# An audio tower on one core: gamma, the scan's input and softplus of the middle part rearranged

## The chip, the cores and the metric

The kernel runs on one core of a Trainium2 chip. The metric is the device time of one execution in microseconds. Five engines work side by side, each through its own instruction list in order: TensorE (PE), VectorE (DVE), ScalarE (ACT), GpSimd (POOL) and SyncE (SP), which here only starts transfers. They wait for one another through semaphores.

## The reference

16 sequences of 256 positions and 192 channels go through five parts. `_layernorm` is without gamma and beta.

```
h = tok(x)                      # windowed attention, max-pooled queries: 256 -> 128 positions
h = h + attn(_layernorm(h))     # linear attention; ends with its own layer norm, gamma, beta
h = h + ffn(_layernorm(h))      # one of three experts per sequence, gelu
h = h + scan(_layernorm(h))     # selective scan over 128 positions
h = h + ffn2(_layernorm(h))     # relu, two products, layer norm with gamma and beta

attn: y = x + x_attn @ W_proj + b_proj
      return (y - mean(y)) * rsqrt(var(y) + 1e-5) * gamma + beta
scan: delta = softplus(x @ W_delta.T + delta_bias)
      A_bar = exp(delta * A);  B_bar = (A_bar - 1) / A * (x @ W_B.T)
      h_t = A_bar * h_(t-1) + B_bar * x;  y_t = sum over 16 states of h_t * (x @ W_C.T)
```

softplus(z) is computed as max(z, 0) + ln(1 + exp(-|z|)).

## The kernel before

The 16 sequences are worked in four groups of four (`GB = 4`); positions lie on the 128 partitions, or, transposed, the channels do: 128 in one tile and the other 64, twice, in a second. A group passes through three threads: `attention(g)` (the first part), `middle(g)` (linear attention, experts, and delta for the scan) and `scan(g)` (24 tiles of the scan, then the last part). `program` (L276) runs six stages. In stage s it interleaves `attention(s)`, `middle(s-1)` and `scan(s-2)`, and in the first two the splitting of the weights. I call them stages 0 to 5; the middle of group g is in stage g+1. Stage 1 has no scan beside it, stage 4 no attention, stage 5 only a scan.

Each thread is a generator on each engine, cut by `yield` into segments. `T_TIMES`, `M_TIMES` and `S_TIMES` give the segments a length by which `program` sorts them into one order per engine. That order is fixed and nothing overtakes: an instruction that waits holds up all that are behind it on its engine.

The middle has 34 segments on each engine. Those that matter here:

- `moments(g, k, ...)` on VectorE takes mean and variance of four sequences (`bn_stats`, `bn_aggr`) into `ln_mv`. `rstd(g, k)` on GpSimd (L442) makes `ln_rs`, the reciprocal deviation, by a power (L448), and `ln_nm`, minus mean times it (L446, L450). `apply(g, k, src)` on ScalarE (L666) writes `xn` = src x `ln_rs` + `ln_nm` in four ops (L670). k is 0 to 3 in one middle; k = 1 is the norm within the linear attention, of `p_y`.
- After k = 1 VectorE multiplies all of `xn` by gamma, the row R_AG of `bc` (L1438), and adds it to `h` (L1441), to which GpSimd has added beta already. Then come `moments` for k = 2.
- In VectorE's order of stages 2 to 4 the following stands between `moments` for k = 1 and that for k = 2: a scan tile's `tile_bx` (L1509) and `tile_scan` (L1518), the attention's reciprocal and scaling (L1372, L1378; not in stage 4), a product (L1525), the next tile's L1509 and L1518, then L1438 and L1441, the next L1525, and attention and scan ops. On GpSimd, `rstd(g, 1)` stands just ahead of `weigh` (L530), whose result the second L1509 waits for, and of the sum `add_product` (L523).
- At the end of a middle, after k = 3, TensorE transposes `xn` into banks 3 and 4 of PSUM. `hi_parts` on ScalarE copies them as float16 to `x_h` and `x_d` (L614, L615). VectorE copies both banks as float32 to `s_x`, the scan's input, and then makes the float16 rests `x_l` and `x_e` (`lo_parts`, L1294, L1298). TensorE waits for all of these and makes two products of 128x512 for delta, five matmuls each (L821 to L825).
- VectorE scales each with its bias into `s_z` (L1496). ScalarE makes Abs, Exp and Ln of 128x1024 (L735, L737, L739), with a table load ahead of Ln, and VectorE combines them into `s_dt` (L1501).
- Behind that the next stage begins: VectorE's `moments` k = 0 of the next group, GpSimd's `rstd(g, 0)`, then `weigh` of the scan's first tile. ScalarE's `scan_exp` (L747) and `scan_less` (L756) start each tile.

## Time and profile before

| | us |
|---|---|
| median of 3 runs | 906.65 |
| lowest and highest | 904.63, 907.36 |
| the profiled execution | 903.58 |
| its span, first to last instruction | 901.8 |
| TensorE, matmuls busy | 686.8 (76%) |
| VectorE busy | 639.4 (71%) |
| GpSimd busy | 431.1 (48%) |
| ScalarE busy | 387.4 (43%) |

The profile is of one execution. "Busy" is the time in which an engine has an instruction running; matmuls overlap, so a busy TensorE need not be at its peak. L12 is line 12 of the kernel. In the lists, `out<-in` names the tiles written and read. The stages run from 0 to about 97 us, to 242, to 434, to 628, to 790 and to the end.

### The profile page before, as it was taken

Reading aid. Unit: us, or ns where it says so; the run is one execution under the profiler, and the core shown is the slowest. Engines: PE = TensorE matmul, PEld = TensorE weight load, DVE = VectorE, ACT = ScalarE, POOL = GpSimd, SP = SyncE. Lnnn points to the kernel's source line nnn. Section 1 sums busy time; section 2 is a strip of 40 time slices with the busy share of each in tenths; the row PEclk is TensorE's granted clock in tenths of the full one; section 3 lists DMA queues with packets and bytes.
Section 4 is the critical chain, followed back from the end, with each engine's and each line's share of the span. In section 5 each row is a group of like instructions: output and inputs, shape, how many; then the busy total and the mean of one; then the engine's idle time right before and its main releaser. Section 6 shows DMA issues by size and latency. Waiting matters only on the chain.

```text
span 901.8 us, 12672 instructions
## 1 busy us (share of the span) xinstructions
PE 686.8 (76%) x4458; PEld 460.5 (51%) x4458; DVE 639.4 (71%) x1068; ACT 387.4 (43%) x644; POOL 431.1 (48%) x480
## 2 busy tenths in 40 slices
PE   3775699586599997897689977895799669566643
PEld 2664569576345763584345844583357238222222
DVE  4478554764487779956696699856886883499983
ACT  3356363445546433533655334435452431444410
POOL 5022230321157656722557647411675752189961
PEclk9979598789789997999799989999899979879985
DMA  5133210100000000000000000000000000000000
GB/s 184 36 125 121 80 59 13 70 13 1 1 12 1 12 2 12 1 13 1 17 14 1 13 1 1 1 2 4 14 1 1 1 1 1 1 17 1 0 0 19
DMA packets 8878, 19.59 MB, mean 22 GB/s; under 512 B 1993, under 2 KB 4713, under 8 KB 8049
## 3 DMA queue, kind: packets, MB, share of 16 engines
q1 hardware_dynamic: 7088, 15.63, 5.0%
q10 hardware_dynamic: 1728, 3.15, 1.2%
q8 instruction: 38, 0.62, 0.3%
q14 instruction: 24, 0.19, 0.1%
HBM read 17.20 MB, written 1.57 MB: 21 GB/s over the span
## 4 chain that ended last, share of the span: by engine, by line
PE 43%; DVE 34%; issue 10%; ACT 6%; POOL 5%; DMA 1%; DVEq 0%; POOLq 0%; SPq 0%; ACTq 0%
DVE scan_arena L1518 10%; DVE scan_arena L1509 5%; PE ps L821 5%; PE ps L825 4%; PE ps L824 4%; PE ps L823 4%; PE ps L822 4%; PE ps L1106 3%; PE ps L1058 3%; PE ps L1034 3%; PE ps L1047 2%; PE ps L1022 2%; PE ps L891 2%; POOL ln_rs L448 2%; DVE scan_arena L1525 2%
## 5 line engine op out<-in xcount | busy, mean ns | idle before, releaser
L530 POOL TENSOR_TENSOR scan_arena<-scan_arena,s_x 128x512 f32<-128x512 f32 x96 | 151.3, 1576 | 102.1 <-ACT scan_arena L756 102.1
L1518 DVE TENSOR_TENSOR_SCAN scan_arena<-scan_arena 128x512 f32<-128x512 f32 x96 | 168.9, 1759 | 3.3
L821 PE MATMUL ps<-x_h,sw_h 128*128 128x512 f16 x200 | 83.9, 419 | 105.8 <-DVE scan_arena L1525 53.8
L523 POOL TENSOR_TENSOR scan_arena<-scan_arena 128x512 f32<-128x512 f32 x88 | 126.4, 1437 | 21.2 <-DVE scan_arena L1525 21.1
L747 ACT ACTIVATE scan_arena<-s_dt,a_all 128x512 f32<-128x512 f32 x96 | 68.4, 716 | 75.1 <-DVE scan_arena L1518 75.0
L821 PEld LDWEIGHTS ps<-x_h,sw_h 128*128 128x128 f16 x200 | 20.9, 104 | 152.2 <-DVE scan_arena L1525 75.6
L822 PE MATMUL ps<-x_l,sw_h 128*128 128x512 f16 x200 | 82.6, 413 | 0.0
L1509 DVE SCALAR_TENSOR_TENSOR scan_arena<-ps,ra_all,scan_arena 128x512 f32<-128x512 f32 x96 | 71.0, 740 | 16.2 <-POOL scan_arena L530 14.2
L824 PE MATMUL ps<-x_d,sw_d 128*128 128x512 f16 x200 | 82.3, 411 | 0.0
L823 PE MATMUL ps<-x_h,sw_l 128*128 128x512 f16 x200 | 82.1, 410 | 0.0
L825 PE MATMUL ps<-x_e,sw_d 128*128 128x512 f16 x200 | 82.1, 410 | 0.0
L436 POOL TENSOR_TENSOR t_qm<-t_qa,headmask 128x1024 f32<-128x1024 f32 x16 | 30.4, 1902 | 85.8 <-DVE t_qa L1303 85.8
L1525 DVE SCALAR_TENSOR_TENSOR scan_arena<-ps,scan_arena 128x512 f32<-128x512 f32 x96 | 65.8, 686 | 4.2 <-PE ps L825 2.2
L756 ACT ACTIVATE scan_arena<-scan_arena 128x512 f32<-128x512 f32 x96 | 59.6, 625 | 1.3
L445 POOL TENSOR_SCALAR ln_ve<-ln_mv 128x4 f32<-128x4 f32 x16 | 3.7, 231 | 116.6 <-DVE ln_mv L1275 116.6
L620 ACT ACTIVATE t_p<-t_p 128x512 f32<-128x512 f32 x48 | 30.1, 626 | 54.2 <-DVE t_p L1338 53.9
L1334 DVE TENSOR_REDUCE t_mx<-ps 128x4 f32<-128x512 f32 x48 | 32.7, 680 | 17.0 <-PE ps L891 16.8
L1319 DVE TENSOR_TENSOR t_p<-ps,t_p 128x512 f16<-128x512 f32 x48 | 32.5, 681 | 14.4 <-ACT t_p L630 14.3
L891 PE MATMUL ps<-t_ka,t_qm 128*128 128x128 f32 x256 | 39.4, 318 | 0.0
L549 POOL TENSOR_SCALAR kn_ve<-kn_mv 128x4 f32<-128x4 f32 x8 | 1.9, 232 | 77.7 <-DVE kn_mv L1275 77.7
L1481 DVE SCALAR_TENSOR_TENSOR h<-ps,m_w,h 128x192 f32<-128x192 f32 x16 | 6.7, 418 | 45.5 <-PE ps L1108 45.5
L891 PEld LDWEIGHTS ps<-t_ka,t_qm 128*128 128x128 f32 x256 | 37.8, 231 | 1.4 <-issue 0.4
(272 smaller groups left out, 1801.5 us busy)
## 6 DMA issues: line engine op xcount, KB each, us to landing
scan_arena<-in_w_scan_dram SPq DMA_DIRECT2D x5, 1280.0 KB
x_raw<-in_x_t_dram ACTq DMA_DIRECT2D x12, 256.0 KB, 2.7
scan_arena<-in_w_exp_dram SPq DMA_DIRECT2D x3, 768.0 KB
w<-in_w_dram SPq DMA_DIRECT2D x1, 1728.0 KB
out_dram<-scan_arena SPq DMA_DIRECT2D x4, 384.0 KB, 2.6
scan_arena<-in_w_att_dram SPq DMA_DIRECT2D x1, 1152.0 KB
scan_arena<-in_w_att_dram SPq DMA_DIRECT2D x1, 576.0 KB
s_dt<-in_x_t_dram SPq DMA_DIRECT2D x2, 256.0 KB, 5.7
```

The costliest lines, as they stand in the source:

```text
L523: tt(s_acc[:, half, :], s_acc[:, half, :], s_h[:, k % NH, :], ALU.add).then_inc(s_sum.sem, 1)
L530: tt(s_w[:, i % NW, :], s_w[:, i % NW, :], s_x[:, i // N1, :], ALU.mult).then_inc(s_wxs.sem, 1)
L747: act(s_a[:, i % NA_, :], s_dt[:, i // N1, :], ACT.Exp, scale=a_all[:, i:i + 1]).then_inc(s_as.sem, 1)
L821: mm(o, a[0], b[0], start=True, stop=False)
L822: mm(o, a[0], b[1], start=False, stop=False)
L823: mm(o, a[1], b[0], start=False, stop=False)
L824: mm(o, a[2], b[2], start=False, stop=False)
L825: return mm(o, a[3], b[3], start=False, stop=True)
L891: last = mm(o, t_qm[:, w, 2 * j:2 * j + 2, :], t_ka[:, w, :], start=True, stop=True)
L1509: stt(out=w, in0=bank(scan_bank(g, i, 0)), scalar=ra_all[:, i:i + 1], in1=w, op0=ALU.mult, op1=ALU.mult).then_inc(s_bx.sem, 1)
L1518: e.tensor_tensor_scan(s_h[:, i % NH, :], s_a[:, i % NA_, :], s_w[:, i % NW, :], 0.0, ALU.mult, ALU.add).then_inc(s_hs.sem, 1)
L1525: stt(out=st, in0=bank(scan_bank(g, k, 1)), scalar=1.0 / WS, in1=st, op0=ALU.mult, op1=ALU.mult).then_inc(s_pr.sem, 1)
```

## The change

For k = 1 GpSimd makes only the reciprocal deviation. Right behind the moments VectorE makes (p_y - mean) x gamma, one op per sequence, and one segment later h = that x deviation + h, again one op per sequence. The four ScalarE ops of `apply(g, 1, ...)` are gone, and `duplicate` counts the remaining ones. ScalarE copies the scan's input behind `hi_parts(g, 3)`, bank 4 first, then, once `x_l` is made, bank 3; VectorE's `x_e` waits for the first copy. Abs and Exp run on each half of 512 as soon as its `s_z` is there, then Ln on each; VectorE combines half by half. The scan's first tile waits for the first half, tile 16 (`i == N1`) for the second.

```diff
         ln_stats, ln_aggr, ln_norm = signal("ln_stats", 4 * GB), signal("ln_aggr", 4 * GB), signal("ln_norm", 3 * GB)
...
@@ rstd, GpSimd
-                e.tensor_scalar(ln_nu[:, :], ln_mv[:, :, 0], -1.0, None, ALU.mult).then_inc(ln_eps.sem, 1)
-                wait(e, ln_eps, g, 2 * k + 2)
-                tt(ln_rs[:, :], ln_ve[:, :], minus_half[:, :], ALU.pow).then_inc(ln_pow.sem, 1)
-                wait(e, ln_pow, g, k + 1)
+                if k != 1:
+                    e.tensor_scalar(ln_nu[:, :], ln_mv[:, :, 0], -1.0, None, ALU.mult).then_inc(ln_eps.sem, 1)
+                n = k - int(k > 1)
+                wait(e, ln_eps, g, 2 * n + 2 + (int(k > 1) if k != 1 else -1))
+                tt(ln_rs[:, :], ln_ve[:, :], minus_half[:, :], ALU.pow).then_inc(ln_rstd.sem if k == 1 else ln_pow.sem, 1)
+                if k == 1:
+                    return
+                wait(e, ln_pow, g, n + 1)
                 tt(ln_nm[:, :], ln_nu[:, :], ln_rs[:, :], ALU.mult).then_inc(ln_rstd.sem, 1)
...
@@ middle, ScalarE
-                apply(g, 1, p_y)
...
                 hi_parts(g, 3)
-                yield
-                yield
-
-                wait(e, s_zs, g, 2)
-                act(s_u[:, :, :], s_z[:, :, :], ACT.Abs).then_inc(s_abs.sem, 1)
-                wait(e, s_abs, g, 1)
-                act(s_u[:, :, :], s_u[:, :, :], ACT.Exp, scale=-1.0).then_inc(s_exp.sem, 1)
-                wait(e, s_exp, g, 1)
-                act(s_u[:, :, :], s_u[:, :, :], ACT.Ln, bias=1.0).then_inc(s_ln.sem, 1)
+                again(e, s_wxs, g, NT)
+                act(s_x[:, 1, :], bank(4), ACT.Copy).then_inc(s_xc.sem, 1)
+                wait(e, g_lo, g, 7)
+                act(s_x[:, 0, :], bank(3), ACT.Copy).then_inc(s_xc.sem, 1)
+                yield
+                yield
+
+                for s in range(2):
+                    wait(e, s_zs, g, s + 1)
+                    act(s_u[:, s, :], s_z[:, s, :], ACT.Abs).then_inc(s_abs.sem, 1)
+                    wait(e, s_abs, g, s + 1)
+                    act(s_u[:, s, :], s_u[:, s, :], ACT.Exp, scale=-1.0).then_inc(s_exp.sem, 1)
+                for s in range(2):
+                    wait(e, s_exp, g, s + 1)
+                    act(s_u[:, s, :], s_u[:, s, :], ACT.Ln, bias=1.0).then_inc(s_ln.sem, 1)
                 yield
 
             def scan_exp(g, i):
+                if i == N1:
+                    wait(e, s_dlt, g, 2)
...
@@ lo_parts, VectorE
+                    if n == 3:
+                        wait(e, s_xc, g, 1)
                     tt(x_e[:, q, :], bank(4), x_d[:, q, :], ALU.subtract).then_inc(g_lo.sem, 1)
...
@@ middle, VectorE
                 moments(g, 1, p_y, lambda b: wait(e, p_ys, g, b // 2 + 1))
-                yield
-                yield
-                wait(e, ln_norm, g, 2 * GB)
-                tt(p_y[:, :, :], xn[:, :, 0:C], bc[:, R_AG, :].unsqueeze(1).to_broadcast([P, GB, C]), ALU.mult).then_inc(p_g.sem, 1)
-                wait(e, p_g, g, 1)
+                wait(e, ln_aggr, g, 2 * GB)
+                for b in range(GB):
+                    stt(out=p_y[:, b, :], in0=p_y[:, b, :], scalar=ln_mv[:, b, 0:1], in1=bc[:, R_AG, :], op0=ALU.subtract,
+                        op1=ALU.mult).then_inc(p_g.sem, 1)
+                yield
+                wait(e, ln_rstd, g, 2)
                 wait(e, p_be, g, 1)
-                tt(hg, hg, p_y[:, :, :], ALU.add).then_inc(p_h.sem, 1)
-                yield
-                moments(g, 2, hg, lambda b: wait(e, p_h, g, 1))
+                for b in range(GB):
+                    wait(e, p_g, g, b + 1)
+                    stt(out=hg[:, b, :], in0=p_y[:, b, :], scalar=ln_rs[:, b:b + 1], in1=hg[:, b, :], op0=ALU.mult,
+                        op1=ALU.add).then_inc(p_h.sem, 1)
+                yield
+                yield
+                moments(g, 2, hg, lambda b: wait(e, p_h, g, b + 1))
...
-                wait(e, g_hi, g, 8)
-                again(e, s_wxs, g, NT)
-                e.tensor_copy(s_x[:, 0, :], bank(3)).then_inc(s_xc.sem, 1)
-                e.tensor_copy(s_x[:, 1, :], bank(4)).then_inc(s_xc.sem, 1)
                 lo_parts(g, 3)
...
-                wait(e, s_ln, g, 1)
                 wait(e, s_zs, g, 2)
                 again(e, s_as, g, NT)
-                stt(out=s_dt[:, :, :], in0=s_z[:, :, :], scalar=0.0, in1=s_u[:, :, :], op0=ALU.max, op1=ALU.add).then_inc(s_dlt.sem, 1)
+                for s in range(2):
+                    wait(e, s_ln, g, s + 1)
+                    stt(out=s_dt[:, s, :], in0=s_z[:, s, :], scalar=0.0, in1=s_u[:, s, :], op0=ALU.max, op1=ALU.add).then_inc(s_dlt.sem, 1)
```

## Rows read from the trace of the kernel before

**Rows 1.** The page, chain that ended last: share of the span by engine.

```profile
PE 43%; DVE 34%; issue 10%; ACT 6%; POOL 5%; DMA 1%; DVEq 0%; POOLq 0%; SPq 0%; ACTq 0%
```

**Rows 2.** Windows, stages 1, 2, 4: from:to length, busy us (x instructions), PEclk, DMA.

```profile
97.00:242.00 145.00, 114.94 (x858) 92.93 (x856) 79.05 (x164) 68.92 (x114) 32.80 (x38) 0.81 0.09 30
242.00:434.00 192.00, 160.79 (x1104) 108.20 (x1105) 146.66 (x256) 88.97 (x155) 104.85 (x115) 0.93 0.02 6
...
628.00:790.00 162.00, 125.91 (x697) 76.18 (x696) 114.12 (x191) 65.93 (x110) 83.47 (x95) 0.89 0.01 3
```

**Rows 3.** Chain of waits, end of stage 2: start us, us, what.

```profile
420.30 0.49 ACT x_d L615
...
421.42 0.68 DVE s_x L1491
...
422.70 0.61 DVE x_e L1298
...
429.31 1.06 ACT arena L737
...
430.39 1.28 ACT L739
```

**Rows 4.** Timeline, end of stage 2: start, us, engine, line, op, names [idle before <-releaser].

```profile
423.40 0.38 PE L821 MATMUL ps<-x_h,sw_h 128*128 128x512 f16 x1 [2.84 <-DVE x_e L1298]
...
428.22 1.06 ACT L735 ACTIVATE arena<-arena 128x1024 f32<-128x1024 f32 x1 [7.44 <-DVE arena L1496]
...
428.44 1.24 DVE L1281 TENSOR_SCALAR scan_arena<-scan_arena,kn_mv,kn_rs 128x192 f32<-128x192 f32 x4
...
432.77 1.22 DVE L1501 SCALAR_TENSOR_TENSOR s_dt<-arena 128x1024 f32<-128x1024 f32 x1 [2.83 <-ACT arena L739]
```

**Rows 5.** Windows over the delta products, stages 2 and 4; the third last number is PEclk.

```profile
423.40:427.50 4.10, 4.10 (x12) 1.59 (x12) 2.98 (x13) 0.00 (x0) 1.27 (x2) 0.58 0.00 0
...
777.40:781.90 4.50, 4.47 (x11) 1.64 (x12) 2.01 (x10) 0.00 (x0) 1.27 (x2) 0.50 0.02 4
```

**Rows 6.** The page, groups by line: xcount | busy us, mean ns | idle before.

```profile
L1525 DVE SCALAR_TENSOR_TENSOR scan_arena<-ps,scan_arena 128x512 f32<-128x512 f32 x96 | 65.8, 686 | 4.2 <-PE ps L825 2.2
L756 ACT ACTIVATE scan_arena<-scan_arena 128x512 f32<-128x512 f32 x96 | 59.6, 625 | 1.3
...
L1481 DVE SCALAR_TENSOR_TENSOR h<-ps,m_w,h 128x192 f32<-128x192 f32 x16 | 6.7, 418 | 45.5 <-PE ps L1108 45.5
```

**Rows 7.** Timeline of VectorE and ScalarE, end of stage 4.

```profile
779.76 0.75 DVE L1496 TENSOR_SCALAR arena<-ps,dbias 128x512 f32<-128x512 f32 x1 [1.11 <-PE ps L825]
781.89 0.75 DVE L1496 TENSOR_SCALAR arena<-ps,dbias 128x512 f32<-128x512 f32 x1 [1.38 <-PE ps L825]
...
788.49 1.28 ACT L747 ACT_TABLE_LOAD   x1
```

**Rows 8.** Timeline of VectorE, stage 1, gamma and residual.

```profile
171.32 0.96 DVE L1438 TENSOR_TENSOR arena<-xn,bc 128x768 f32<-128x768 f32 x1 [3.08 <-ACT xn L670]
172.31 0.96 DVE L1441 TENSOR_TENSOR h<-h,arena 128x768 f32<-128x768 f32 x1
```

**Rows 9.** Timeline of stage 2, gamma and residual.

```profile
348.89 0.75 DVE L1509 SCALAR_TENSOR_TENSOR scan_arena<-ps,ra_all,scan_arena 128x512 f32<-128x512 f32 x1 [0.50 <-POOL scan_arena L530]
...
350.05 2.15 POOL L530 TENSOR_TENSOR scan_arena<-scan_arena,s_x 128x512 f32<-128x512 f32 x1
...
351.06 1.96 DVE L1438 TENSOR_TENSOR arena<-xn,bc 128x768 f32<-128x768 f32 x1
...
353.06 1.25 DVE L1441 TENSOR_TENSOR h<-h,arena 128x768 f32<-128x768 f32 x1
```

**Rows 10.** Timeline of VectorE, stage 4, before gamma.

```profile
714.16 0.75 DVE L1509 SCALAR_TENSOR_TENSOR scan_arena<-ps,ra_all,scan_arena 128x512 f32<-128x512 f32 x1 [1.72 <-POOL scan_arena L530]
```

**Rows 11.** Single lines: xcount: ns shortest/median/longest, first and last start.

```profile
L448 POOL TENSOR_TENSOR ln_rs<-ln_ve,minus_half x16: 1024/1037/2287, 99.8 to 769.0; 128x4 f32<-128x4 f32 x16
...
L1286 DVE COPY xn<-xn x12: 293/454/1299, 103.1 to 772.2; 128x256 f32<-128x256 f32 x12
```

More of the change, by code:

```diff
@@ L211, in tower @@
         c_bcast, c_bcs = once("c_bcast"), once("c_bcs")
-        ln_stats, ln_aggr, ln_norm = signal("ln_stats", 4 * GB), signal("ln_aggr", 4 * GB), signal("ln_norm", 4 * GB)
-        ln_pow = signal("ln_pow", 4)
-        ln_eps, ln_rstd, ln_dup = signal("ln_eps", 8), signal("ln_rstd", 4), signal("ln_dup", 3)
+        ln_stats, ln_aggr, ln_norm = signal("ln_stats", 4 * GB), signal("ln_aggr", 4 * GB), signal("ln_norm", 3 * GB)
+        ln_pow = signal("ln_pow", 3)
+        ln_eps, ln_rstd, ln_dup = signal("ln_eps", 7), signal("ln_rstd", 4), signal("ln_dup", 3)
         x_in, x_in0 = signal("x_in", 16 * GB), [once(f"x_in0_{b}") for b in range(GB)]
@@ L1283, in duplicate @@
             def duplicate(g, n):
-                wait(e, ln_norm, g, GB * ((1, 3, 4)[n]))
+                wait(e, ln_norm, g, GB * (n + 1))
                 e.tensor_copy(xn[:, :, C:C + CR], xn[:, :, P:C]).then_inc(ln_dup.sem, 1)
@@ L1434, in middle @@
                 moments(g, 1, p_y, lambda b: wait(e, p_ys, g, b // 2 + 1))
+                wait(e, ln_aggr, g, 2 * GB)
[4 more added lines that the diff above has]
+                wait(e, ln_rstd, g, 2)
+                wait(e, p_be, g, 1)
+                for b in range(GB):
+                    wait(e, p_g, g, b + 1)
+                    stt(out=hg[:, b, :], in0=p_y[:, b, :], scalar=ln_rs[:, b:b + 1], in1=hg[:, b, :], op0=ALU.mult,
+                        op1=ALU.add).then_inc(p_h.sem, 1)
                 yield
                 yield
-                wait(e, ln_norm, g, 2 * GB)
-                tt(p_y[:, :, :], xn[:, :, 0:C], bc[:, R_AG, :].unsqueeze(1).to_broadcast([P, GB, C]), ALU.mult).then_inc(p_g.sem, 1)
-                wait(e, p_g, g, 1)
-                wait(e, p_be, g, 1)
-                tt(hg, hg, p_y[:, :, :], ALU.add).then_inc(p_h.sem, 1)
-                yield
-                moments(g, 2, hg, lambda b: wait(e, p_h, g, 1))
+                moments(g, 2, hg, lambda b: wait(e, p_h, g, b + 1))
                 yield
```

6 lines of the change are left out of this document (3 added, 3 removed).

## The prediction

> **What bounds the kernel now.** I read the page's chain of waits first, for the engines on which the end hangs. It says TensorE 43%, VectorE 34%, "issue" 10%, ScalarE 6%, GpSimd 5% [rows 1]: no engine is the bound alone. Then the windows by stage: in the stages of 97 to 242, 242 to 434 and 628 to 790 us (group 0's middle, group 1's, group 3's; the stage of group 2's middle repeats the second), VectorE is busy 55%, 76% and 70% of the time [rows 2]. So a shorter instruction pays only where the chain runs through it. The chain in order of time shows that it does at the end of the middle: x_d's copy on ScalarE, two s_x copies, x_l and x_e on VectorE, the two delta products, Abs, Exp, table load, Ln, with hardly a gap [rows 3]. Last, VectorE's timeline around gamma and the residual (L1438, L1441).
>
> All of it happens four times, once per group. I go through the edits and count what each takes off the path.
>
> **A. s_x on ScalarE.** Before, x_d ends at 420.79, VectorE makes s_x[0], s_x[1], x_l and x_e in turn (each about 0.60 us behind the other), x_e ends at 423.31 [rows 3], and TensorE starts at 423.40, after 2.84 us of idleness [rows 4]. After, VectorE starts x_l at once (to 421.49 with its latency) while ScalarE copies bank 4 into s_x[1] (to about 421.3, by x_d's 0.49). Then they swap banks: x_e on VectorE, s_x[0] on ScalarE, both over at about 422.1. TensorE starts at 422.2: 1.2 us earlier, the price of the two copies. The new waits (x_e for the first copy, the second copy for x_l) each come at most 0.1 us after the engine would be free. Behind ScalarE's wait for the previous scan's input multiplications only idle time is queued: ScalarE stood idle 7.44 us before Abs at 428.22 [rows 4], and the scan's last multiplication stands far ahead in GpSimd's order. If the hand-overs cost more and ScalarE is last, 0.6 of the 1.2 stays. 4 x 1.2 = **4.8 us** (2.4 to 4.8).
>
> **B. Softplus in halves.** Before, from Abs at 428.22 to the start of VectorE's combining op (L1501) at 432.77 are 4.55 us, and that op takes 1.22 [rows 4]. After, the first half's Abs and Exp run while TensorE still makes the second product: its result leaves VectorE's L1496 well over 1.3 us before the second's. What follows the second L1496 is Abs, Exp (a 128x512 ScalarE op between SBUF tiles takes 0.625 us, L756 [rows 6]; 0.64 with the hand-over), the table load 1.30, two Ln of which the second adds 0.50, as x_d behind x_h does [rows 3]: 0.64 + 0.64 + 1.30 + 0.62 + 0.50 + 0.02 = 3.72. Then the second combining op, 128x512, at 0.69 (L1525 [rows 6]) in place of 1.22. Gain 0.83 + 0.53 = 1.36 us in three stages. The last of the four differs: there Exp needs its own table load, and the chain goes on over ScalarE (a third load at 788.49), not over VectorE. From the second L1496's end, 782.64, to that load are 5.85 us [rows 7]. After, Abs of half 0 starts at 780.51, the load of Exp's table ends at 782.5, Exp of half 0 at 783.1, then 0.64 + 0.64 + 1.30 + 1.12 = 3.7, to 786.8: gain 1.7. That the scan's first Exp now waits for the first half alone adds nothing: in three stages GpSimd's first multiplication comes after the next group's deviation, in the last ScalarE is busy with the second Ln and its load anyway. 3 x 1.36 + 1.7 = **5.8 us**; 4.0 if each ScalarE op costs 0.1 us more.
>
> **C. Gamma and residual.** Removed: L1438 and L1441 on VectorE, four normalising ops on ScalarE (L670), two small GpSimd ops (L446 and L450 for this k). Added: 8 scalar_tensor_tensor of 128x192. No row has this op with all operands in SBUF. Four 128x192 tensor_scalar (L1281) take 1.24, 0.31 each [rows 4]; the same op out of PSUM takes 0.418 alone (L1481) [rows 6]; a quarter of L1441 without disturbance is 0.24 [rows 8]. I take 0.31, the same shape in the same back-to-back pattern: 8 x 0.31 = 2.48 us a stage, 1.9 to 3.3. As VectorE's order is fixed, the gain up to the next scan product is: the idleness that goes, plus what is removed, less 2.48.
> Stage 1: 3.08 idle (waiting for L670) + 1.95 [rows 8] - 2.48 = 2.55. The power of the deviation on GpSimd ends while VectorE does the gamma ops and the attention's reciprocal and scaling, so no wait replaces the old one.
> Stages 2 and 3: about 0.2 + 0.50 idle (the latter for L530, which stands behind the deviation in GpSimd's queue [rows 9]) + 1.96 + 1.25 - 2.48 = 1.45 each. L530 itself comes 0.6 us earlier, the two GpSimd ops being gone, and VectorE reaches L1509 only after the four residual ops, 1.24 us later than now: that idleness goes.
> Stage 4: 1.72 idle [rows 10] + 3.2 - 2.48 = 2.44.
> But these two ops ran beside GpSimd's multiplications: L1438 took 1.96 where it takes 0.96 undisturbed [rows 8, 9], and the L530 beside it took 2.15, not the 1.3 of a quiet one. The new ops read as many elements, also twice from SBUF, and in stages 2 to 4 fall beside the power (1.04 to 2.29 [rows 11]) and the sums and multiplications. The disturbance of the pair before was 3.21 - 1.92 = 1.29; the new ops may be spared it or suffer it all. I take half, 0.65, in three stages. 2.55 + 2 x 1.45 + 2.44 - 1.95 = **5.9 us** (0.5 with 0.42 each and the full disturbance; 10 with 0.24 and none).
> A rule speaks against the edit: the Trainium skill, "SBUF — State Buffer", section "Who interferes with whom", says that a VectorE instruction with two SBUF inputs and a GpSimd instruction that reads SBUF exclude each other for their whole length, whichever began first. The trace agrees in kind (0.96 against 1.96). By it eight short ops have eight chances to be locked out where two had two; that is the last rival below.
>
> **D. TensorE's clock in the delta products.** With 1.2 us less idleness before them, the products begin sooner after the transposes. In stage 2 the first matmul runs at the high level (0.38 us [rows 4]) and the clock falls within the burst: 0.58 over it, 0.50 in stage 4 [rows 5], that is mostly the 1.2 GHz level of 1.2 and 2.4. Before it TensorE had been idle for 2.84 us. The burst lasts 4.0 us (423.40 to the second L1496, 427.44) in stages 2 and 3 and 4.4 in the others; wholly at the high level it would be 4.0 x 0.58 = 2.3 and 2.2, so 1.7 or 2.2 less. Nothing shows whether a gap of 1.6 us spares the fall. Where the burst still began high (stages 2 and 3), I take half of the 1.2 us by which it starts earlier: 2 x 0.6 = **1.2 us** (0 to 7.8).
>
> **Sum.** 4.8 + 5.8 + 5.9 + 1.2 = 17.7 us. The work around is in fixed order on every engine, so what a stage gains here shifts all that is behind it; the removed L670 frees ScalarE, which waited there, and is worth nothing more. The profiled execution took 903.58 us (span 901.8): 885.9 after. The median of the runs is 3.07 above it: **889.0 us**.
>
> **Rivals.**
> 1. The mid-stage part is given back: GpSimd's and VectorE's ops disturb each other fully, or the earlier scan product only waits for GpSimd. C is about 0: 903.58 - 11.8 + 3.07 = 894.8. For it: the L530 and L1438 rows; against it: stage 1, where GpSimd has nothing else to do. Chance 0.19.
> 2. The clock does not fall in the products: A + B + C + 7.8 = 24.3, so 882.4. For it: the idleness before the burst shrinks by two fifths. Against: the clock is at the lower level for the whole burst in stage 4 already. Chance 0.12.
> 3. Much of the change does nothing or is paid back: the order Abs, Exp, Abs, Exp costs two more table loads in each of four groups (8 x 1.28 = 10.3), leaving 899.3. Against: in stage 2 Exp (429.31) starts right behind Abs (428.22 + 1.06) with no load [rows 3, 4]. Gain under 2.7 us needs a second mishap. Chance 0.05.
> 4. Slower: each of the 24 short VectorE ops in stages 2 to 4 meets a GpSimd multiplication and waits it out, 1.26 us (30 us in all; without any disturbance C is 7.85, so the sum is 4.8 + 5.8 + 7.85 + 1.2 - 30.2 = -10.6): 917. For it: a copy of 0.29 us (L1286) took up to 1.30 beside GpSimd [rows 11]. Against: in that stretch GpSimd has three or four such ops, not 24, and its median was 0.45. It decides from a mean wait of 0.8 us per op. Chance 0.04.
> The forecast itself has 0.60, with 884 to 894 as its own range.
>
> **How the numbers follow.** 0.3% is 2.7 us, about what this measurement can tell. Faster by more: the forecast, rivals 1 and 2 and most of 3, 0.94; within it 0.02, slower 0.04. The range takes in rival 1 and the lower ends of B and C with D at nothing, up to 898, and reaches to rival 2, 882.
>
> **What would show it.** Right: x_l starts with no gap behind x_d and the delta products some 1.4 us after it; the first Abs ends before the last delta matmul; 3.7 us from the second L1496 to the second Ln's end; the residual ops begin without waiting in stages 1 to 4; L1509 behind them has no idleness. Wrong: short ops of 0.5 us or more in the new lines, a table load between Abs and Exp in the first three groups, GpSimd or TensorE as the new releaser of the scan product behind the residual, or a later stage that is longer than now by what its forerunner gained.

## The result: 898.4 us, a gain less than half of the one predicted

The changed kernel takes 898.38 us (median of 4 runs, 896.34 to 898.89); the kernel before, on the same chip, 905.77 (median of 4, 904.63 to 907.36). The ratio is 0.9913, with a 95% interval of 0.9889 to 0.9937. So the change gains 7.4 us where the prediction said 17.7, and its 898.4 stands just outside the range (882 to 898). "Faster by more than 0.3%" was right. The profiled execution took 898.74 us, with a span of 896.7; before it was 903.58, with a span of 901.8.

That the miss of the range looks so small is partly luck. The prediction put the median 3.07 us above the profiled execution, as it was before; after the change the median lies 0.36 us below it. Between the two profiled executions the gain is 4.8 us, and between their spans 5.1.

The page of the changed kernel: the chain of waits by engine, to be read against [rows 1], and one group of section 5.

```profile
PE 46%; DVE 34%; issue 8%; ACT 6%; POOL 5%; DMA 1%; DVEq 0%; POOLq 0%; SPq 0%; ACTq 0%
...
L1347 DVE TENSOR_REDUCE t_mx<-ps 128x4 f32<-128x512 f32 x48 | 32.7, 681 | 20.0 <-PE ps L902 19.7
```

TensorE's share of the chain rose from 43% to 46%. The second line shows one place, a small part of that rise: VectorE's maximum over the scores waits 20.0 us in all for TensorE's score matmuls (L902). Before, the same op (then L1334) waited 17.0.

The timeline of VectorE, middle of stage 2, with gamma's and the residual's new ops:

```profile
338.69 1.41 DVE L1450 SCALAR_TENSOR_TENSOR arena<-arena,ln_mv,bc 128x192 f32<-128x192 f32 x4
...
343.60 0.69 DVE L1540 SCALAR_TENSOR_TENSOR scan_arena<-ps,scan_arena 128x512 f32<-128x512 f32 x1
344.21 3.31 DVE L1457 SCALAR_TENSOR_TENSOR h<-arena,ln_rs,h 128x192 f32<-128x192 f32 x4
347.44 0.74 DVE L1524 SCALAR_TENSOR_TENSOR scan_arena<-ps,ra_all,scan_arena 128x512 f32<-128x512 f32 x1
348.21 1.22 DVE L1533 TENSOR_TENSOR_SCAN scan_arena<-scan_arena 128x512 f32<-128x512 f32 x1
349.47 0.69 DVE L1540 SCALAR_TENSOR_TENSOR scan_arena<-ps,scan_arena 128x512 f32<-128x512 f32 x1
352.29 0.69 DVE L1347 TENSOR_REDUCE t_mx<-ps 128x4 f32<-128x512 f32 x1 [2.13 <-PE ps L902]
```

L1450 are the gamma ops, L1457 the residual ops; L1524, L1533, L1540 and L1347 are the former L1509, L1518, L1525 and L1334. Four residual ops (L1457) take 3.31 us where the four gamma ops of the same shape (L1450) take 1.41. Then, at 350.16, VectorE stops for 2.13 us until the scores are there; before, it did not stop at this place. Compare [rows 9]: there the old pair took 1.96 and 1.25, behind the scan tile's L1509 and not ahead of it.

GpSimd beside the residual ops, the same stretch:

```profile
343.69 1.26 POOL L534 TENSOR_TENSOR scan_arena<-scan_arena,s_x 128x512 f32<-128x512 f32 x1
...
344.94 0.70 POOL L525 COPY scan_arena<-scan_arena 128x512 f32<-128x512 f32 x1
345.60 1.37 POOL L534 TENSOR_TENSOR scan_arena<-scan_arena,s_x 128x512 f32<-128x512 f32 x1
```

The single residual ops end at 345.17, 345.85, 347.18 and 347.51. The three GpSimd ops end at 344.95, 345.64 and 346.97: each of the first three short ops ends 0.21 or 0.22 us after one of GpSimd's. GpSimd gets an op in between any two of them while it has work.

TensorE in the same stretch (the first matmul of a scan product, then the scores):

```profile
344.35 0.39 PE L832 MATMUL ps<-x_h,sw_h 128*128 128x512 f16 x1 [1.21 <-DVE scan_arena L1540]
...
348.23 0.61 PE L832 MATMUL ps<-x_h,sw_h 128*128 128x512 f16 x1 [2.63 <-DVE scan_arena L1524]
...
350.34 3.37 PE L902 MATMUL ps<-t_ka,t_qm 128*128 128x128 f32 x16
```

TensorE's product at 348.23 waited 2.63 us for L1524, which VectorE reaches only after the residual ops. In TensorE's fixed order the 16 score matmuls stand behind that product. TensorE came back from this wait at the lower clock level (0.61 us for the first matmul instead of 0.39), and the scores take 3.37 us. Now TensorE in the kernel before at the same place, and VectorE's maximum:

```profile
349.75 0.38 PE L821 MATMUL ps<-x_h,sw_h 128*128 128x512 f16 x1
...
350.83 1.95 PE L891 MATMUL ps<-t_ka,t_qm 128*128 128x128 f32 x16
```

```profile
354.83 0.68 DVE L1334 TENSOR_REDUCE t_mx<-ps 128x4 f32<-128x512 f32 x1
```

There the two products followed one another without a gap, the scores took 1.95 us, beside VectorE's gamma op, and the maximum did not wait.

The wait of 2.63 us and the lower clock level make the 2.13 us together. Two estimates: at the high level the product took 1.08 us (349.75 to 350.83), and in run 12 below the maximum started 1.09 us after the first such score matmul; with these two it could have started at 350.40, after 0.24 us of idleness. And without the wait, but at the lower level throughout, the 4.06 us from the product to the maximum would have begun at 345.60 and ended at 349.66, before VectorE was free at 350.16. Stage 3 of run 3 below bears out the second; no run shows the first.

**Where the time went.** Nearly every VectorE instruction stands in both kernels in the same order. So I took, for each, its start after the change less its start before it (both from the start of the span), and call this its lag. The change of the lag over a stretch is what the stretch gained (negative) or lost:

| us | stage 1 | stage 2 | stage 3 | stage 4 | sum | predicted |
|---|---|---|---|---|---|---|
| A, s_x copies | -1.19 | -1.19 | -0.97 | -1.19 | -4.54 | -4.8 |
| B, softplus | -1.13 | -1.11 | -1.10 | -1.70 | -5.04 | -5.8 |
| C, gamma and residual | -2.12 | +3.71 | +2.91 | +0.50 | +5.00 | -5.9 |
| D, delta products | +0.07 | +0.50 | +0.34 | +0.08 | +0.99 | -1.2 |
| all other stretches | | | | | -1.54 | 0 |
| at the end | | | | | -5.13 | -17.7 |

"Other stretches" are code that is the same in both, above all the attention ahead of stage 1's gamma, where the changed kernel was 2.4 us ahead before any edit acted.

### The profile page after: what moved, and what is told of

It reads as the page before. It is cut to its first block, busy times and chain, and to the rows that moved or that the text cites. A ratio compares the mean times of both kernels' runs of the same rounds, so it can differ in the third digit from the quotient of the medians.

```text
span 896.7 us, 12689 instructions
## 1 busy us (share of the span) xinstructions
PE 692.0 (77%) x4458; PEld 460.5 (51%) x4458; DVE 640.5 (71%) x1088; ACT 387.3 (43%) x648; POOL 425.3 (47%) x472
## 3 DMA queue, kind: packets, MB, share of 16 engines
HBM read 17.20 MB, written 1.57 MB: 21 GB/s over the span
## 4 chain that ended last, share of the span: by engine, by line
PE 46%; DVE 34%; issue 8%; ACT 6%; POOL 5%; DMA 1%; DVEq 0%; POOLq 0%; SPq 0%; ACTq 0%
DVE scan_arena L1533 10%; DVE scan_arena L1524 5%; PE ps L832 5%; PE ps L836 4%; PE ps L835 4%; PE ps L833 4%; PE ps L834 4%; PE ps L1117 3%; PE ps L902 3%; PE ps L1069 2%; PE ps L1045 2%; PE ps L1058 2%; PE ps L1033 2%; DVE ln_st L1283 2%; DVE scan_arena L1540 2%
## 5 line engine op out<-in xcount | busy, mean ns | idle before, releaser
L534 POOL TENSOR_TENSOR scan_arena<-scan_arena,s_x 128x512 f32<-128x512 f32 x96 | 147.2, 1533 | 100.5 <-ACT scan_arena L767 100.5
L1533 DVE TENSOR_TENSOR_SCAN scan_arena<-scan_arena 128x512 f32<-128x512 f32 x96 | 168.5, 1755 | 3.3
L527 POOL TENSOR_TENSOR scan_arena<-scan_arena 128x512 f32<-128x512 f32 x88 | 130.1, 1478 | 30.2 <-DVE scan_arena L1540 30.0
L834 PE MATMUL ps<-x_h,sw_l 128*128 128x512 f16 x200 | 84.0, 420 | 0.0
L1524 DVE SCALAR_TENSOR_TENSOR scan_arena<-ps,ra_all,scan_arena 128x512 f32<-128x512 f32 x96 | 71.1, 741 | 13.9 <-POOL scan_arena L534 11.9
L1540 DVE SCALAR_TENSOR_TENSOR scan_arena<-ps,scan_arena 128x512 f32<-128x512 f32 x96 | 65.9, 687 | 4.3 <-PE ps L836 2.2
L1347 DVE TENSOR_REDUCE t_mx<-ps 128x4 f32<-128x512 f32 x48 | 32.7, 681 | 20.0 <-PE ps L902 19.7
L902 PE MATMUL ps<-t_ka,t_qm 128*128 128x128 f32 x256 | 40.3, 323 | 0.0
L902 PEld LDWEIGHTS ps<-t_ka,t_qm 128*128 128x128 f32 x256 | 38.7, 235 | 1.8 <-issue 1.0
```

The lines of the kernel that those rows point to most:

```text
L527: tt(s_acc[:, half, :], s_acc[:, half, :], s_h[:, k % NH, :], ALU.add).then_inc(s_sum.sem, 1)
L534: tt(s_w[:, i % NW, :], s_w[:, i % NW, :], s_x[:, i // N1, :], ALU.mult).then_inc(s_wxs.sem, 1)
L834: mm(o, a[1], b[0], start=False, stop=False)
L902: last = mm(o, t_qm[:, w, 2 * j:2 * j + 2, :], t_ka[:, w, :], start=True, stop=True)
L1524: stt(out=w, in0=bank(scan_bank(g, i, 0)), scalar=ra_all[:, i:i + 1], in1=w, op0=ALU.mult, op1=ALU.mult).then_inc(s_bx.sem, 1)
L1533: e.tensor_tensor_scan(s_h[:, i % NH, :], s_a[:, i % NA_, :], s_w[:, i % NW, :], 0.0, ALU.mult, ALU.add).then_inc(s_hs.sem, 1)
```

## Experiments

All are compared with the kernel before, run beside them; the ratio is the time over that of the kernel before, with its 95% interval. Lags are read as above, each in the one profiled execution of the run; "over C" is the change of the lag from the moments ahead of gamma to the second product behind the residual.

**1. Parts A and B alone.** The edits of C undone:

```diff
-                    stt(out=p_y[:, b, :], in0=p_y[:, b, :], scalar=ln_mv[:, b, 0:1], in1=bc[:, R_AG, :], ...)
-                    stt(out=hg[:, b, :], in0=p_y[:, b, :], scalar=ln_rs[:, b:b + 1], in1=hg[:, b, :], ...)
+                tt(p_y[:, :, :], xn[:, :, 0:C], bc[:, R_AG, :]..., ALU.mult)
+                tt(hg, hg, p_y[:, :, :], ALU.add)
```

> The change without its gamma and residual part (C): only s_x on ScalarE (A) and softplus in halves (B). Main theory (the gamma and residual part loses what it wins, in the stages with a scan): A and B keep their worth, 4 x 1.2 + 3 x 1.12 + 1.7 = 9.9 us off 905.8, so about 896, some 2.5 us FASTER than the full change. Rival (C is innocent; A and B gain less in full runs than their own places show, because later stages give it back): A and B alone bring 5 to 7 us at most, 899 to 901, not faster than the full change (898.4).

Measured: 896.21 us (4 runs), ratio 0.9879 (0.9843 to 0.9916). The median is 2.2 us below that of the full change; the two ratios differ by 0.0034 (3 us), though their intervals overlap. Over C the lag changes by 0.00, -0.01, 0.00 and -0.01 in the four stages, so over C the lags of two kernels with the same code agree to 0.01 us. They do not everywhere: where TensorE sets the time, the same code moved by more (run 6 and the last section).

**2. Part C alone.**

```diff
-                act(s_x[:, 1, :], bank(4), ACT.Copy).then_inc(s_xc.sem, 1)
...
+                e.tensor_copy(s_x[:, 1, :], bank(4)).then_inc(s_xc.sem, 1)
...
-                    act(s_u[:, s, :], s_z[:, s, :], ACT.Abs).then_inc(s_abs.sem, 1)
+                act(s_u[:, :, :], s_z[:, :, :], ACT.Abs).then_inc(s_abs.sem, 1)
```

> Only the gamma and residual part, A and B undone. Main theory: stage 1 gains 2.1 us, stages 2 and 3 lose 3.7 and 2.9, stage 4 loses 0.4: 4.9 us slower than before, about 910. Rival (C is innocent): 0 to 3 us faster than before, 903 to 906. Whatever the clock does before the change's places, the time between VectorE's last bn_aggr for k = 1 and the next attention max (t_mx) should be 3 us or more longer than before in stages 2 and 3.

Measured: 912.69 us (10 runs), ratio 1.0064 (1.0044 to 1.0084): slower than before by 0.6%. Over C: -2.13, +4.18, +3.25, +0.49, a sum of +5.8. The loss was larger than the 4.9 us expected. It belongs to C and needs neither A nor B.

**3. The residual ops one segment later**, behind the next scan tile; everything else as in the changed kernel.

```diff
                 yield
+                yield
                 wait(e, ln_rstd, g, 2)
...
-                yield
                 moments(g, 2, hg, ...)
```

> The full change, but the four residual ops stand one segment later, where the residual stood before: behind the next scan tile's input product and scan, not ahead of them. Theory 1 (place: ahead of the scan tile they hold up the input product that TensorE waits for, and TensorE's next product and scores no longer run beside them): stages 2 and 3 lose at most 0.5 us each in place of 3.7 and 2.9, time 892 to 894. Theory 2 (port alone: each short two-input op is shut out by GpSimd wherever it stands): the ops take 3 us here too and the time stays within 2 us of 898.4.

Measured: 890.64 us (4 runs, 888.80 to 895.06), ratio 0.9828 (0.9781 to 0.9876), 1.4 us below the range of theory 1. Over C: -2.12, +0.47, +0.48, -0.18. Of the 3.71 and 2.91 us lost in stages 2 and 3 all but half a microsecond is back. VectorE, stage 2:

```profile
342.08 0.69 DVE L1540 SCALAR_TENSOR_TENSOR scan_arena<-ps,scan_arena 128x512 f32<-128x512 f32 x1
342.68 0.74 DVE L1524 SCALAR_TENSOR_TENSOR scan_arena<-ps,ra_all,scan_arena 128x512 f32<-128x512 f32 x1
343.46 1.64 DVE L1533 TENSOR_TENSOR_SCAN scan_arena<-scan_arena 128x512 f32<-128x512 f32 x1
345.02 2.35 DVE L1458 SCALAR_TENSOR_TENSOR h<-arena,ln_rs,h 128x192 f32<-128x192 f32 x4
347.29 0.68 DVE L1540 SCALAR_TENSOR_TENSOR scan_arena<-ps,scan_arena 128x512 f32<-128x512 f32 x1
347.89 0.68 DVE L1347 TENSOR_REDUCE t_mx<-ps 128x4 f32<-128x512 f32 x1
```

and TensorE:

```profile
342.83 0.39 PE L832 MATMUL ps<-x_h,sw_h 128*128 128x512 f16 x1 [1.21 <-DVE scan_arena L1540]
...
345.00 1.95 PE L902 MATMUL ps<-t_ka,t_qm 128*128 128x128 f32 x16
```

Now L1524 follows L1540 at once, the second product follows the first without a gap and both run at the high clock, and the scores (345.00 to 346.95) are done before VectorE wants them. The idle time of 2.13 us is gone. Only one of the four residual ops is held here (1.36 us, the others 0.41), since GpSimd has only one op left in this stretch.

In stage 3 TensorE worked at the lower level in this run too, and still nothing waits:

```profile
538.34 0.63 PE L832 MATMUL ps<-x_h,sw_h 128*128 128x512 f16 x1
...
540.08 1.95 PE L902 MATMUL ps<-t_ka,t_qm 128*128 128x128 f32 x16
```

```profile
541.30 0.67 DVE L1347 TENSOR_REDUCE t_mx<-ps 128x4 f32<-128x512 f32 x1
```

So the order is enough to protect VectorE: with the residual ops behind the scan tile, scores that start behind a product at the lower level still come in time.

**4. The residual ops with one input from SBUF** (the kernel leaves out the addition of h):

```diff
-                    stt(out=hg[:, b, :], in0=p_y[:, b, :], scalar=ln_rs[:, b:b + 1], in1=hg[:, b, :], ...)
+                    ts(hg[:, b, :], p_y[:, b, :], ln_rs[:, b:b + 1], None, ALU.mult)
```

> The full change, but the four residual ops leave the addition of h out (h becomes p_y x deviation), so each has one input in SBUF in place of two; the place is that of the change. Theory 2 (exclusion by GpSimd because of the second SBUF input): the four ops take 1.4 us in stages 2 to 4 as in stage 1, in place of 3.3 and 4.0; with 1.9 us less three times and TensorE started sooner the time is 890 to 893. Theory 1 (place alone): the ops' length is not what counts; they shorten the time by less than 2 us even if they are short, since VectorE then waits for TensorE's scores. If the ops stay at 3.3 us, GpSimd's hold has nothing to do with the second input.

Measured: 897.26 us (4 runs, 893.93 to 901.24), ratio 0.9877 (0.9835 to 0.9918). The intervals of this kernel and the changed one overlap, so I go by the trace. The line by itself (shortest, median and longest in ns), and the four ops of stage 2:

```profile
L1457 DVE TENSOR_SCALAR h<-arena,ln_rs x16: 301/653/1360, 169.3 to 716.0; 128x192 f32<-128x192 f32 x16
...
344.46 2.98 DVE L1457 TENSOR_SCALAR h<-arena,ln_rs 128x192 f32<-128x192 f32 x4
```

Undisturbed such an op takes 0.30 us, but four of them still take 2.98 beside GpSimd (3.31 with two inputs): one SBUF input less does not spare them. Over C: -2.52, +3.04, +3.08, +0.18. The Trainium skill ("SBUF — State Buffer", section "Who interferes with whom") also names a tensor_scalar in a two-port mode as excluding GpSimd; 2.98 us agrees with it, but no run here separates the mode from the number of inputs. So this op was a poor test of my second theory; what it shows is that this form of the op is held almost as long.

**5. Part A alone**, and **6. part B alone**, each on the kernel before.

```diff
-                e.tensor_copy(s_x[:, 1, :], bank(4)).then_inc(s_xc.sem, 1)
...
+                act(s_x[:, 1, :], bank(4), ACT.Copy).then_inc(s_xc.sem, 1)
...
```

```diff
-                act(s_u[:, :, :], s_z[:, :, :], ACT.Abs).then_inc(s_abs.sem, 1)
...
+                for s in range(2):
+                    wait(e, s_zs, g, s + 1)
+                    act(s_u[:, s, :], s_z[:, s, :], ACT.Abs).then_inc(s_abs.sem, 1)
...
```

> The kernel before with part A alone: ScalarE copies the scan's input s_x from the two banks, VectorE's two copies go. Both kernels' traces put VectorE 1.20 us ahead per stage at this point, in each of four stages. If parts A and B of the forecast stand beside each other without interfering: 4 x 1.20 = 4.8 us, 905.9 - 4.8 = 901.1 us (range 899.5 to 902.5), and the delta products of stages 1 to 3 behave as in the kernel before. Rival: the copies only give time because softplus is halved too (A alone is then hidden behind softplus): 904 to 906 us.

> The kernel before with part B alone: Abs, Exp and Ln in two halves and the delta op in two. By the lags of the changed kernel 1.11 us in stages 1 to 3 and 1.70 us in stage 4, together 5.0 us: 905.9 - 5.0 = 900.9 us (range 899.5 to 902.5). A and B together measured 896.2, a gain of 9.7; if they add up, the gains of these two single runs sum to 9.7 within 1.5 us. Rival: one part needs the other (the first half's Abs starts earlier only because ScalarE's copies took the place of VectorE's): B alone then gains under 2 us, 904 us or more.

Measured: A 899.19 us (9 runs), ratio 0.9942 (0.9924 to 0.9959), a gain of 5.4 beside the 904.55 of this chip, 0.3 us more than the expected range allowed. B 899.62 (5 runs), ratio 0.9955 (0.9932 to 0.9979), a gain of 4.9. Together 10.3, where both at once gained 9.7: within the noise they add up, and neither needs the other.

B's lags here are -1.13, -1.11, -1.11 and -1.70. The first three are about the same in most kernels that have B. They are smaller where TensorE made the delta products wholly at the high level: -0.59 in stage 3 of runs 3 and 9 and in stage 2 of run 10, -1.03 in stage 1 of runs 4 and 10. In stage 3 of run 3 the second `s_z` comes while ScalarE still works on the first half (both L1510 take 1.41 us together, Abs and Exp of both halves 2.47), so halving hides less. The last stage's -1.70 stands only where its products ran wholly at the lower level; elsewhere it is -0.91 to -1.13, and -1.65 in run 12.

**7. A and B, and C's new form in stage 1 only.**

```diff
+                if g == 0:
+                    for b in range(GB):
+                        stt(out=p_y[:, b, :], in0=p_y[:, b, :], scalar=ln_mv[:, b, 0:1], in1=bc[:, R_AG, :], ...)
...
+                if g:
+                    tt(p_y[:, :, :], xn[:, :, 0:C], bc[:, R_AG, :]..., ALU.mult).then_inc(p_g.sem, 1)
...
+                    tt(hg, hg, p_y[:, :, :], ALU.add).then_inc(p_h.sem, 1)
```

> Parts A and B, and part C (gamma while the reciprocal deviation is made, residual in one op per batch) in the first stage alone, where no scan runs beside it; stages 2 to 4 keep the old form. Theory 1 (C gains where VectorE alone sets the time, and loses where the scan's tile and TensorE's product and scores stand behind the residual ops): 896.2 - 2.1 = 894.1 us (range 892.5 to 895.5). Rival (C's ops are dearer everywhere than the ones they replace): 896 us or more.

Measured: 894.25 us (4 runs), ratio 0.9884 (0.9848 to 0.9920). The median is where it was expected, but against the kernel before it is no better than A and B alone (0.9879), so the times do not show the 2.1 us. The trace does: over C it is -2.13, -0.01, 0.00, 0.00, beside a course of the clock elsewhere that differs by as much.

**8. GpSimd's work beside the residual cut short** in stages 2 to 4; the rest of these three tiles stays unweighed.

```diff
-                tt(s_w[:, i % NW, :], s_w[:, i % NW, :], s_x[:, i // N1, :], ALU.mult)
+                m = 32 if g < 3 and i in (17, 18, 19) else GT
+                tt(s_w[:, i % NW, 0:m], s_w[:, i % NW, 0:m], s_x[:, i // N1, 0:m], ALU.mult)
```

> The changed kernel, but GpSimd's weighing of the scan tiles 17, 18 and 19 of the first three groups does only the first 32 of 512 columns (the rest of these tiles stays unweighed): so next to nothing of GpSimd stands beside the residual ops of stages 2 to 4. Theory 1 has two parts that add: GpSimd lengthens the four residual ops from 1.41 to 3.31, 3.31 and 3.99 us (6.4 us in all, and some 0.6 us a stage on the scan op before them), and the residual's place ahead of the scan tile delays TensorE's product and scores, on which VectorE then idles (2.13 and 1.68 us). With GpSimd short the four ops take 1.41 us, the idle time before t_mx stays over 1 us, and the kernel takes 898.4 - 6.4 - 1.8 = 890.2 us (range 888 to 892.5). Theory 2 (place alone decides; the length is made up by less idle time behind it): the ops take 1.41 us but the time falls by under 2.5 us, to 896 us or more. Theory 3 (length alone decides): the idle time before t_mx goes as well, and the time falls below 888 us.

Measured: 895.48 us (4 runs), ratio 0.9885 (0.9848 to 0.9922). By the time this is no verdict: 2.9 us gained, between the theories. The place itself is clearer. VectorE, stages 2 and 3:

```profile
345.87 1.75 DVE L1458 SCALAR_TENSOR_TENSOR h<-arena,ln_rs,h 128x192 f32<-128x192 f32 x4
...
351.95 0.69 DVE L1348 TENSOR_REDUCE t_mx<-ps 128x4 f32<-128x512 f32 x1 [1.69 <-PE ps L903]
...
541.35 1.75 DVE L1458 SCALAR_TENSOR_TENSOR h<-arena,ln_rs,h 128x192 f32<-128x192 f32 x4
...
546.99 0.69 DVE L1348 TENSOR_REDUCE t_mx<-ps 128x4 f32<-128x512 f32 x1 [1.25 <-PE ps L903]
```

TensorE, stage 2:

```profile
348.33 0.61 PE L833 MATMUL ps<-x_h,sw_h 128*128 128x512 f16 x1 [1.07 <-DVE scan_arena L1525]
...
350.44 2.36 PE L903 MATMUL ps<-t_ka,t_qm 128*128 128x128 f32 x16
```

With GpSimd almost out of the way the ops take 1.75 instead of 3.31, and VectorE still idles 1.69 and 1.25 us for the scores. So the idleness does not need the long residual ops; TensorE again came back at the lower level. Over C: -2.13, +1.62, +1.17, -1.50; that is 5.8 us better than the changed kernel's, of which the whole run kept 2.9. In the profiled execution the lag goes from -6.01 to -3.21 in stage 3 ahead of gamma, in code that is the same in both; the changed kernel lost 1.1 us there.

**9. Run 3 again**, with more rounds, beside the next three.

> The changed kernel with the four residual ops one segment later, behind the next scan tile, as measured once (890.6 us, ratio 0.983); repeated beside the next three for a direct comparison. Theory 1 (the residual's place ahead of the scan tile costs 2 to 3 us in stages 2 and 3): 888 to 893 us, ratio 0.980 to 0.987. Rival (the first measurement was a lucky course of the clock): 895 us or more, ratio 0.989 or more.

Measured: 892.55 us (6 runs), ratio 0.9854 (0.9827 to 0.9880). Over C -2.13, +0.48, +0.47, -0.20, the same as in run 3 within 0.02, though the median was 1.9 us longer. The interval of the ratio lies wholly below the changed kernel's (0.9889 to 0.9937).

**10. The gamma ops one segment later too**, against runs 3 and 9.

```diff
                 moments(g, 1, p_y, lambda b: wait(e, p_ys, g, b // 2 + 1))
+                yield
                 wait(e, ln_aggr, g, 2 * GB)
...
                 yield
-                yield
                 wait(e, ln_rstd, g, 2)
```

> As the run before, and the four gamma ops one segment later too, behind the scan tile that now follows them. Theory 1 carried on: the gamma ops (1.41 us) no longer hold up a scan tile and TensorE's product behind it, and what they cost is hidden in later idle time or stays equal: 886.5 to 890.5 us, at or up to 2 us below the run before. Rival (theory of length): in their new place the gamma ops stand beside GpSimd's weighing and stretch from 1.41 to about 3 us in three stages, 3 x 1.6 = 4.8 us: 893 to 896 us.

Measured: 896.69 us (8 runs), ratio 0.9902 (0.9877 to 0.9927). My theory carried on was wrong. The rival had the mechanism, and the time is 0.7 us above its range, as the ops stretched by more than it said. Over C: -2.28, +1.84, +1.73, -0.15. VectorE, stage 2:

```profile
340.77 4.36 DVE L1451 SCALAR_TENSOR_TENSOR arena<-arena,ln_mv,bc 128x192 f32<-128x192 f32 x4
...
346.96 1.38 DVE L1458 SCALAR_TENSOR_TENSOR h<-arena,ln_rs,h 128x192 f32<-128x192 f32 x4
```

The place between L1540 and L1524 is the bad one: both kinds of short ops stretch there (the gamma ops to 4.36, 4.04 and 3.99 us in stages 2 to 4), and the residual ops, one place on, take 1.38.

**11. All eight ops in the place of the old two**, against runs 3 and 9.

```diff
-                wait(e, ln_aggr, g, 2 * GB)
-                for b in range(GB):
-                    stt(out=p_y[:, b, :], in0=p_y[:, b, :], scalar=ln_mv[:, b, 0:1], in1=bc[:, R_AG, :], ...)
                 yield
                 yield
+                wait(e, ln_aggr, g, 2 * GB)
+                for b in range(GB):
+                    stt(out=p_y[:, b, :], in0=p_y[:, b, :], scalar=ln_mv[:, b, 0:1], in1=bc[:, R_AG, :], ...)
                 wait(e, ln_rstd, g, 2)
```

> The changed kernel with all eight ops (gamma, then residual) in the segment in which the kernel before had its two ops: the form of part C without its move. Theory 1 (the move is what loses, the form itself is worth little): stages 2 to 4 like parts A and B alone with the old form, stage 1 gains less than 2.1 us since the gamma ops no longer go beside the reciprocal deviation: 893 to 897 us. Rival (the form gains in every stage once its place is right): 890.5 us or less.

Measured: 894.49 us (4 runs), ratio 0.9887 (0.9853 to 0.9920), as theory 1 had it. Over C: -2.27, +0.72, +0.72, +0.07. In the old place the new form loses 0.7 us in stages 2 and 3 against the old one: the gamma ops take 2.70 and the residual ops 1.40 us, where the old pair took 1.96 and 1.25 [rows 9]. Stage 1 keeps its gain even so, which theory 1 did not expect: what goes there is the wait for ScalarE (3.08 us, [rows 8]), not the wait for the deviation.

**12. The residual as one op in the changed kernel's place** (the factor of the reciprocal deviation is left out).

```diff
-                for b in range(GB):
-                    stt(out=hg[:, b, :], in0=p_y[:, b, :], scalar=ln_rs[:, b:b + 1], in1=hg[:, b, :], ...)
+                tt(hg, hg, p_y[:, :, :], ALU.add)
```

> The changed kernel, with its place for the residual, but the residual as one op of 128x768 that adds y to h; the factor of the reciprocal deviation is left out. The kernel before ran this op in 0.96 to 1.25 us. If each of the four short ops can be held by an op of GpSimd (theory of length: number of ops decides), the one op takes 1.0 to 2.5 us in stages 2 to 4 instead of 3.31, 3.31 and 3.99: 898.4 - 3.5 = 895 us (range 892.5 to 896.5). Rival (what counts is how much of GpSimd's work stands there, not the number of ops): the op still ends behind two of GpSimd's, 3 us or more, and the time is 897 to 899.5 us.

Measured: 891.27 us (4 runs), ratio 0.9855 (0.9820 to 0.9890), 1.2 us below the expected range. Over C: -2.58, +0.59, +0.70, -2.39. VectorE, then GpSimd and TensorE, stage 2:

```profile
343.38 1.57 DVE L1456 TENSOR_TENSOR h<-h,arena 128x768 f32<-128x768 f32 x1
...
345.64 2.08 DVE L1531 TENSOR_TENSOR_SCAN scan_arena<-scan_arena 128x512 f32<-128x512 f32 x1
...
348.69 0.69 DVE L1347 TENSOR_REDUCE t_mx<-ps 128x4 f32<-128x512 f32 x1 [0.24 <-PE ps L902]
```

```profile
342.87 1.26 POOL L534 TENSOR_TENSOR scan_arena<-scan_arena,s_x 128x512 f32<-128x512 f32 x1
...
344.12 1.30 POOL L525 COPY scan_arena<-scan_arena 128x512 f32<-128x512 f32 x1
```

```profile
345.67 0.61 PE L832 MATMUL ps<-x_h,sw_h 128*128 128x512 f16 x1 [0.25 <-DVE scan_arena L1522]
...
347.60 1.95 PE L902 MATMUL ps<-t_ka,t_qm 128*128 128x128 f32 x16
```

One op of as many elements is held once and takes 1.57 us in the same place in which four take 3.31; now GpSimd is the one that waits (its copy takes 1.30 instead of 0.70). TensorE's wait ahead of the second product falls from 2.63 to 0.25 us and the idle time before the maximum from 2.13 to 0.24. The median is 7.1 us below the changed kernel's, where I had expected 3.5. The residual itself is shorter by 1.74, 1.75 and 2.75 us in stages 2 to 4, which is 6.2 us.

This does not show that the length alone makes the place dear. In run 8 the residual took 1.75 us in the same place, nearly as short, and VectorE still idled 1.69 us. Two things differ. In run 12 GpSimd's full multiplication holds the scan op L1531 (2.08 us, 1.23 in run 8), which covers 0.9 us of the same wait. And TensorE was back at the high level before the scores: from the first matmul of the second product to the maximum it is 3.02 us in run 12, 3.62 in run 8 and 4.06 in the changed kernel. So three things meet in this place: how long VectorE stays in it, what covers TensorE's product behind it, and TensorE's clock level. The runs do not price them singly.

## Why the prediction failed, step by step

- **What bounds the kernel.** Right as far as it went (no engine alone). What it lacked was TensorE's order around the middle: I read VectorE's timeline there and never asked which TensorE instruction stands behind the product that waits for L1509.
- **A, s_x copies: right.** -1.19 us in three stages, -0.97 in one, 1.2 forecast. Alone it measured 5.4 us for 4.8 forecast.
- **B, softplus: mechanism right, a little too large.** From the second L1510's end to the last Ln's end 3.79 us, 3.72 forecast. The rest is the combining op: its second half ends 0.90 us behind the last Ln, where I had counted 0.69, because the first half's op still holds VectorE (both together take 1.29 us). Hence 1.11 for 1.36. The last stage's 1.7 was right in this kernel; that took the products at the lower level, as the prediction assumed (run 6). No table load stood between Abs and Exp in the first three groups; rival 3 did not happen.
- **C, gamma and residual: the step that failed.** Forecast 5.9 us gained, found 5.0 lost; that is 10.9 us of the 12.6 us by which the span's gain fell short. Stage 2 shows how, by the lags between shared instructions: gamma ops ahead of a scan tile +1.44, the scan op behind them, beside GpSimd, +0.35, residual ops less the wait for L530 that went +2.65, the old pair gone and the quieter scan op -3.31, idleness before the maximum +2.22, a later small wait for TensorE +0.36; together +3.71. Three things were wrong in the step:
  1. Its rule, "the idleness that goes, plus what is removed, less 2.48", treats VectorE as alone. I even wrote that the wait at L1509 goes because VectorE "reaches L1509 only after the four residual ops, 1.24 us later than now". That later L1509 is the damage: TensorE's product and, behind it, the scores hang on it. The old pair stood behind L1509, beside TensorE's products and scores, and the move lost that cover. It brought 2.13 us of idleness in stage 2 and 1.68 in stage 3, which needs TensorE's lower clock level too, by the estimate above; runs 3 and 9 remove all of it.
  2. The disturbance, 0.65 us a stage, was taken as half of what the old pair suffered. It was 1.9, 1.9 and 2.6 us for the residual ops (3.31, 3.31 and 3.99 for 1.41). It goes by how many of the ops meet one of GpSimd's: three of the four here, one of four in run 3, and in run 12 the one op once. Rival 4 named the mechanism but priced it at 1.26 us for each of 24 ops, so high that it was given a chance of 0.04. Found were 6.4 us over the twelve residual ops, 0.53 each, and nothing for the twelve gamma ops in their place (1.41 us in each stage), though the scan op behind them took 0.6 us longer (1.87 for 1.23 in stage 2).
  3. The undisturbed op takes 0.35 us back to back (four in 1.41 with the last one's tail) and not 0.31: 0.3 us a stage. Stage 1, where nothing disturbs, gained 2.12 for 2.55.
- **D, the clock in the delta products: wrong sign.** In stage 2 TensorE is idle 1.69 us ahead of the products instead of 2.84, but the burst then ran at the lower level from its first matmul. Window over it in the changed kernel, to be read against [rows 5]:

```profile
420.10:424.20 4.10, 4.05 (x10) 1.55 (x11) 2.89 (x12) 0.91 (x2) 1.27 (x2) 0.50 0.00 0
```

  0.50 instead of 0.58. Having less idleness ahead did not keep the clock up here. Stages 2 and 3 lost 0.50 and 0.34 us; 1.2 gained was forecast. Run 6, which changes nothing ahead of the products, loses 0.43 and 0.60 in the same places, so such a loss needs no A; there the lower level began at 418.09, ahead of the transposes. The open question of the prediction, whether a gap of 1.6 us spares the fall, has no one answer in these runs. In stage 3 of run 3 it did, with a granted clock of 1.00 over the burst and 0.89 us gained:

```profile
608.41 0.38 PE L832 MATMUL ps<-x_h,sw_h 128*128 128x512 f16 x1 [1.71 <-ACT s_x L737]
```

  Run 9 repeats this in the same stage, run 10 shows it in stages 1 and 2 and run 4 in stage 1, where 2.03 us were gained. In the other 28 of the 33 bursts in stages 1 to 3 of the kernels with A the first matmul was at the lower level. And where stage 2 or 3 has the high level, B loses half a microsecond of its gain (run 6), so B and D do not simply add.
- **The rivals.** Rival 1 (C is given back) was the nearest, at 0.19: the mechanism "disturb each other" was half of it, and it stopped at nothing where C went below nothing. I gave C as low as 0.5, "full disturbance", and did not let it be negative, though the text itself had the wait at L1509 in hand. That floor is what put the range's upper end too low, by 0.4 us in the median, and by more without the luck told under the result.

**Open.** The stretches in which the code is the same moved by up to 3.8 us between executions, and with them what a median shows of C. Runs 3 and 9 are one kernel: their lags over A, B and C agree to 0.1 us, but ahead of stage 1's gamma one execution has -3.70 and the other +0.11. How the loss in C's place splits between VectorE's long stay and TensorE's clock level is open too. Whether a version with the new form in stage 1 and the old form elsewhere is better than run 9's is not settled: over C it is (-2.1 against -1.4), by the medians it isn't (0.9884 against 0.9854, with overlapping intervals). The best kernel that computes the whole reference is that of runs 3 and 9, with 890.6 and 892.6 us.

## What to carry to other kernels

Before moving an op ahead on an engine with a fixed order, look not at what it waits for but at what will now wait behind it: here the next VectorE instruction released a TensorE product with 16 score matmuls queued after it, and the same four ops one segment later cost 3.2 us less in stage 2. Taking the normalisation from ScalarE into VectorE's ops saves a wait only where there is a long one (stage 1). Splitting an op beside a busy GpSimd lets each piece be held once: four pieces took 3.31 us where one took 1.57. Take a term's lower end below nothing whenever the edit changes the order of an engine.
